# Causal scores of a head pair as two 64-row tiles, with the mask by rows and a GpSimd select

## The diff under test

A pair's two scores are made from 64 rows each, partitions 0 to 63 and 64 to 127, in both `max_scores` and `scores`; the zero half of the queries is gone, and `QS` has half its size. The rows that mask later tiles, and the keys of the same tile that are later than all of the core's own, now lie in both halves and are used by `scores` too. The triangle among the core's own 16 keys of a tile is cleared behind the exponential, by an `affine_select` on GpSimd for each diagonal block (16 partitions, 2 heads x 16 queries), and `values` waits for it. The scheduler's table is told of both. The mask of `max_scores` (L1880) stays.

```diff
-MASK_ROW = HALF_ROWS + MAX_ROW + 2
-ROWS = MASK_ROW + TPH
+SCORE_ROWS = MAX_ROW + 2
+ROWS = SCORE_ROWS + TPH
...
-        QS = cl([2, PAIRS, QUERIES], BF16)
+        QS = cl([PAIRS, QUERIES], BF16)
...
+        def diagonals(n):
+            hf, _, pieces, _ = CELLS[n]
+            return [at for _, kb, _, at in pieces if kb >= TPH * hf]
+
+        def masked_before(n):
+            return sum(bool(diagonals(k)) for k in range(n))
...
-                    parts=[("pe", 0.25 + 0.0008 * w), ("act", 0.05 + 0.00167 * w)])
-                add(("values", n), ("scores", n), ("e_v", TPH * hf + TPH - 1),
+                    parts=[("pe", 0.25 + 0.0004 * w), ("act", 0.05 + 0.00167 * w)])
+                if diagonals(n):
+                    add(("clear", n), ("scores", n), parts=[("pool", 0.2 * len(diagonals(n)))])
+                add(("values", n), ("scores", n), ("clear", n), ("e_v", TPH * hf + TPH - 1),
...
+            nothing = pool.to_reg(0.0)
+
+            def clear_later(n):
+                pool.wait_ge(s_p, n + 1)
+                for at in diagonals(n):
+                    x = pr[0:OWN, slot(n), :, at:at + OWN]
+                    last = v.affine_select(x, x, pattern=[[0, 2], [1, OWN]], compare_op=ALU.is_ge, fill=nothing, base=0,
+                                           channel_multiplier=-1)
+                last.then_inc(s_ok, 1)
...
 # max_scores
-                rows = MASK_ROW if diagonal < 0 else ROWS
+                rows = SCORE_ROWS if diagonal < 0 else ROWS
...
-                    last = mm(o[:, par, :], QS[0:rows, par, hp, P * hf:P * hf + P], KK[m][0:rows, hp, :],
-                              start=True, stop=(diagonal < 0), skip_group_check=True)
+                    r = slice(HALF_ROWS * par, HALF_ROWS * par + rows)
+                    last = mm(o[:, par, :], QS[r, hp, P * hf:P * hf + P], KK[m][r, hp, :], start=True,
+                              stop=(diagonal < 0), skip_group_check=True)
...
 # scores
-                    diagonal = kb >= TPH * hf
+                    rows = ROWS if kb >= TPH * hf else SCORE_ROWS
                     for par in range(2):
-                        last = mm(o[:, par, at:at + P - off],
-                                  KK[kb // TPC][0:MASK_ROW, hp, P * (kb % TPC):P * (kb % TPC) + P],
-                                  QS[0:MASK_ROW, par, hp, P * hf + off:P * hf + P], start=True, stop=not diagonal, skip_group_check=True)
-                    if diagonal:
-                        for par in range(2):
-                            r = slice(64 * par, 64 * par + OWN)
-                            last = mm(o[:, par, at:at + OWN], masks[r, DIAG:DIAG + P], masks[r, EYE:EYE + OWN],
-                                      start=False, stop=True, skip_group_check=True)
+                        r = slice(HALF_ROWS * par, HALF_ROWS * par + rows)
+                        last = mm(o[:, par, at:at + P - off], KK[kb // TPC][r, hp, P * (kb % TPC):P * (kb % TPC) + P],
+                                  QS[r, hp, P * hf + off:P * hf + P], start=True, stop=True, skip_group_check=True)
...
 # values
                 pe.wait_ge(s_p, n + 1)
+                if masked_before(n + 1) > masked_before(n):
+                    pe.wait_ge(s_ok, masked_before(n + 1))
```

More of the change, by code:

```diff
@@ L353, in build @@
         s_mq = [sem("mx_loaded_0"), sem("mx_loaded_1")]
-        s_st, s_p, s_av = sem("scores"), sem("probs"), sem("av")
+        s_st, s_p, s_ok, s_av = sem("scores"), sem("probs"), sem("later_keys_cleared"), sem("av")
         s_rd, s_on, s_og = sem("sums_inverted"), sem("o_normed"), sem("o_gelu")
@@ L696, in set_key_rows @@
                 sp.dma_start(KK[c][HALF_ROWS * par + MAX_ROW:HALF_ROWS * par + HALF_ROWS, :, :].bitcast(U16),
-                             A["c_key_rows"][c % (CHUNKS // HALVES), par].unsqueeze(1).to_broadcast([n, PAIRS, CH])
+                             A["c_key_rows"][c % (CHUNKS // HALVES), 1].unsqueeze(1).to_broadcast([n, PAIRS, CH])
                              ).then_inc(s_kk[c], 16)
@@ L704, in _ @@
                 for h in range(HALVES):
-                    sp.dma_start(QS[MASK_ROW:ROWS, par, :, P * h:P * h + P].bitcast(U16),
+                    sp.dma_start(QS[HALF_ROWS * par + SCORE_ROWS:HALF_ROWS * par + ROWS, :, P * h:P * h + P].bitcast(U16),
                                  A["c_query_rows"].unsqueeze(1).to_broadcast([TPH, PAIRS, P])
@@ L746, in store_queries @@
                 for par in range(2):
-                    sp.dma_start(QS[64 * par:64 * par + MAX_ROW, par, :, q],
+                    sp.dma_start(QS[64 * par:64 * par + MAX_ROW, :, q],
                                  scq[par, :, :, q].rearrange("k (r a) s -> (k r) a s", r=QD)).then_inc(s_qs[h], 16)
@@ L764, in load_maxima @@
                     r = 64 * par + MAX_ROW
-                    sp.dma_start(QS[r:r + 2, par, hp, P * hf:P * hf + P], mp[2 * h:2 * h + 2, k % 2, :]
+                    sp.dma_start(QS[r:r + 2, hp, P * hf:P * hf + P], mp[2 * h:2 * h + 2, k % 2, :]
                                  ).then_inc(s_mq[k % 2], 16)
@@ L813, in _ @@
                 v.memset(brow[k][0:1, :], 1.0).then_inc(s_one, 1)
-            v.memset(QS.rearrange("p a b c -> p (a b c)").bitcast(U32), 0).then_inc(s_zero, 1)
+            v.memset(QS.rearrange("p a b -> p (a b)").bitcast(U32), 0).then_inc(s_zero, 1)
             pool.wait_ge(s_set, 11)
@@ L909, in split_own @@
                 pool.wait_ge(s_qp, h + 1)
-            follow("pool", weights=weights, x_stats=lambda p: rstd(0, p + 1, 2 * (p % GROUPS)), x_quant=x_quantised, h_quant=h_quantised,
+            nothing = pool.to_reg(0.0)
[6 more added lines that the diff above has]
+                last.then_inc(s_ok, 1)
+            follow("pool", clear=clear_later, weights=weights, x_stats=lambda p: rstd(0, p + 1, 2 * (p % GROUPS)), x_quant=x_quantised, h_quant=h_quantised,
                    add_stats=lambda p: rstd(1 if p < GROUPS else 4, p % GROUPS + 1, 2 * (p % GROUPS)),
```

## The computation

```python
Q = _split_heads(x, H)
K = _split_heads(x @ Wk + bk, H)
V = _split_heads(x @ Wv + bv, H)
mask = jnp.where(causal, 0.0, -jnp.inf)
scores = jnp.einsum('bhqd,bhkd->bhqk', Q, K) + mask
attn = jax.nn.softmax(scores, axis=-1)
o = jnp.einsum('bhqk,bhkd->bhqd', attn, V)
return x + jax.nn.gelu(o, approximate=False) @ Wf + bf
```

## The kernel as it stood

| | before |
|---|---|
| median of 3 runs (lowest to highest) | 562.55 us (560.36 to 564.78) |
| profiled execution, slowest of 8 cores: span | 576.2 us (cores 560.3 to 576.2) |
| TensorE busy in the span (matmuls) | 501.9 us, 87% |
| VectorE, ScalarE, GpSimd busy | 375.1, 261.1, 237.3 us |
| scores, L1909 | 384 matmuls, median 217 ns |
| mask of the scores, L1915 | 256 matmuls, median 178 ns |
| maxima, L1873 and their mask L1880 | 96 and 64 matmuls, median 382 and 200 ns |
| values and sums, L1936 | 1536 matmuls, mean 284 ns |
| reduction to maxima, L1462 (VectorE) | 48, mean 1220 ns |
| exponentials, L1181 (ScalarE) | 40, mean 894 ns |
| power operation of 128x2, L791 (GpSimd) | 58, mean 705 ns |

### One profiled run, no edit

How to read it: one execution, slowest core, us unless ns; L and a number is a source line. 1 busy time by engine, 2 the same in 40 slices (tenths; PEclk the granted TensorE clock), 3 DMA queues, 4 the chain that set the end, 5 groups by cost and what they waited for, 6 DMA issues and landing times.

```text
span 576.2 us, 11143 instructions; the slowest of 8 cores (560.3 to 576.2 us)
## 1 busy us (share of the span) xinstructions
PE 501.9 (87%) x4239; PEld 352.4 (61%) x4239; DVE 375.1 (65%) x843; ACT 261.1 (45%) x539; POOL 237.3 (41%) x344
## 2 busy tenths in 40 slices
PE   0199779799999999999998699889899999999984
PEld 0144545455437777886887578756557745756873
DVE  1999788786334445889989896675583396365131
ACT  1133545454344147366676266765535212723431
POOL 4377564344400023547758659989714000000000
PEclk9998798788888788889999899999998597879885
DMA  8533000000000000000002000042341400000000
GB/s 213 135 91 29 2 0 1 1 0 1 1 0 1 2 0 1 1 1 1 1 2 37 1 2 0 1 83 56 56 84 24 94 8 1 4 2 3 3 2 9
DMA packets 19999, 13.73 MB, mean 24 GB/s; under 512 B 6426, under 2 KB 19050, under 8 KB 19948
## 3 DMA queue, kind: packets, MB, share of 16 engines
q1 hardware_dynamic: 18004, 12.49, 10.2%
q10 hardware_dynamic: 1944, 0.55, 0.5%
HBM read 10.78 MB, written 2.10 MB: 22 GB/s over the span
## 4 chain that ended last, share of the span: by engine, by line
PE 56%; DVE 24%; POOL 6%; issue 4%; DMA 4%; ACT 3%; SPq 1%; POOLq 0%; ACTq 0%; DVEq 0%
PE psum L1936 7%; PE psum L1909 5%; PE psum L1685 5%; PE psum L1634 4%; PE psum L1618 4%; PE psum L1873 4%; PE psum L1770 4%; PE psum L1568 3%; PE psum L1915 3%; DVE xn L1294 2%; DVE st L1268 2%; DVE arena L1380 2%; PE psum L1594 2%; DMA ident<-in_c_ident_dram 2%; PE psum L1755 2%
## 5 line engine op out<-in xcount | busy, mean ns | idle before, releaser
L791 POOL TENSOR_TENSOR rs<-ve,mhalf 128x2 f32<-128x2 f32 (+1 forms) x58 | 40.7, 705 | 212.9 <-DVE ve L1274 212.4
L1462 DVE TENSOR_REDUCE arena<-psum 128x2 f32<-128x1024 f32 x48 | 56.6, 1220 | 30.8 <-PE psum L1880 18.3
L1181 ACT ACTIVATE arena<-psum 128x1024 f32<-128x1024 f32 (+1 forms) x40 | 35.1, 894 | 54.7 <-PE psum L1915 31.1
L802 POOL TENSOR_TENSOR hv<-hv,hm 128x704 f32<-128x704 f32 x16 | 26.8, 1677 | 54.6 <-ACT hm L962 54.5
L1568 PE MATMUL psum<-WguT,xqT 128*128 128x352 f32 x128 | 45.3, 498 | 3.4 <-ACT xqT L976 1.2
L1936 PE MATMUL psum<-arena 128*32 128x128 f32 (+7 forms) x768 | 46.0, 284 | 0.0
L1936 PE MATMUL psum<-arena,ones 128*32 128x128 f32 (+7 forms) x768 | 45.7, 284 | 0.0
L1618 PE MATMUL psum<-arena 128*128 128x512 f32 x64 | 37.1, 720 | 8.6 <-DVE th L1308 8.4
L1909 PE MATMUL psum<-arena 114*128 114x128 bf16 (+7 forms) x384 | 42.1, 216 | 2.8 <-DVE arena L1462 1.9
L1936 PEld LDWEIGHTS psum<-arena 128*32 128x32 f32 x768 | 39.6, 132 | 5.0 <-issue 2.8
L1488 DVE RECIPROCAL arena<-psum 64x128 f32<-64x128 f32 x16 | 15.3, 956 | 41.8 <-PE psum L1936 41.5
(11 more groups left out here) (192 smaller groups left out, 1178.4 us busy)
## 6 DMA issues: line engine op xcount, KB each, us to landing
scr_key_parts<-arena SPq DMA_DIRECT2D x8, 192.0 KB, 3.2
arena<-scr_key_parts SPq DMA_DIRECT2D x8, 192.0 KB
X<-in_L_attn_src_dram SPq DMA_DIRECT2D x4, 256.0 KB, 7.2
arena<-in_c_key_rows_dram SPq DMA_DIRECT2D x8, 128.0 KB
arena<-scr_key_parts SPq DMA_DIRECT2D x8, 128.0 KB
arena<-in_L_attn_Wk_dram SPq DMA_DIRECT2D x1, 512.0 KB, 10.5
arena<-in_L_attn_Wq_dram SPq DMA_DIRECT2D x1, 512.0 KB, 10.1
arena<-in_L_attn_Wv_dram SPq DMA_DIRECT2D x1, 512.0 KB, 9.9
```

What stands on the lines that cost most here:

```text
L791: last = v.tensor_tensor(r, ve[:, u, t:t + tiles], mhalf[:, :].to_broadcast([P, tiles]), ALU.pow)
L802: me.wait(me.did(v.tensor_tensor(x, x, m, ALU.add)))
L1181: v.activation(pr[:, slot(n), :, 0:w], both(("scores", n))[0][:, :, 0:w], ACT.Exp).then_inc(s_p, 1)
L1462: v.tensor_reduce(MXP[:, hf, g, 2 * pp:2 * pp + 2, m], both(("max", hf, g, pp, m))[0], AX_X, ALU.max).then_inc(s_mxd, 1)
```

## On the chip

The edit saved 6.0% of the run time.

| | before | after |
|---|---|---|
| median of 4 runs each | 561.62 us | 531.76 us |
| ratio, with its 95% interval | | 0.940 (0.931 to 0.950) |
| profiled execution: span of the slowest core | 576.2 us | 526.3 us |
| TensorE busy in the span | 501.9 us | 425.6 us |
| GpSimd busy in the span | 237.3 us | 257.2 us |

The account below looks back on a forecast made before the run. TensorE was taken to bound the kernel where the change acts. Mask 15, scores 11 and maxima 4 us made 30 us gross; less 11 us, net 19 us off 562.5 gave 543 us, range 527 to 557.

Parts of the forecast that it names:

- the mask matmuls: Mask matmuls behind the scores of 128 diagonal blocks: removing them was to save 15 us of the chain of waits.
- The 64-row tiles: A pair's two matmuls run side by side on TensorE: 11 us off for scores, 4 of a possible 8 for maxima.
- The selects: 128 selects on GpSimd between exponential and values, 0.20 us each, 1.2 us for a cell of six, mostly hidden.
- took 11 us back: Deducted from the 30 us gross for select waits at a half's last cell, filler before 470 us and TensorE clock.
- The clock: Waiting may cost TensorE granted clock (0.76 granted before 470 us); no separate size, part of the 11 us deducted.

## Review

### Why the prediction was right in its direction and short in its size

- **Faster, and in the range: yes.** 543 us with 527 to 557 was forecast, 19 us off; 531.76 us were measured, 30 us off, a ratio of 0.940 (0.931 to 0.950). TensorE did bound the attention before, busy in 110.7 of the 114 us between the first score and the last, and is busy in 61.5 of 82.6 us after.
- **The main cause, which the prediction did not see.** It priced the mask matmuls at their own share of the chain of waits, 15 us. Taking them away alone, with the selects in their place, took 26 us off (575.83 to 550.17 us). But they need not go: with all 256 kept and only made to span 128 rows instead of 16, beside scores over 114, the kernel took 550.04 instead of 576.88 us, 27 us off and a ratio of 0.953 (0.946 to 0.960). And with the masks still over 16 rows, but all of them behind the scores of their cell, it took 549.79 us. What cost the time was that TensorE changed between matmuls over nearly all rows and over 16 rows, twice for each of 128 blocks: six blocks took 1.81 us with the change and 0.80 us without. At 0.17 us for each of 128 blocks this is an estimated 22 us of TensorE's time. The row of the mask shows only the half of this that lies behind the mask's start; the other half stands in the scores' row, which the prediction read as the scores' own work. The Trainium skill, "TensorEngine Tiling (Array Packing)", section "Key Properties", states that changing the tiling mode drains TensorE. The trace agrees: the weights of a mask over 16 rows are loaded 0.22 us behind the start of its scores, those of a mask over 128 rows 0.06 us behind it.
- **The 64-row tiles: over-rated on the path.** They were put at 11 us for the scores and 4 for the maxima. Alone, with the masks of 16 rows still between them, they took 10 us off (575.83 to 565.93 us), and on top of the masks' removal 5 us (550.17 to 544.94 us, both in the same order of the attention and on one chip). That pairs run side by side was right: ten diagonal blocks start within 0.43 us from 64 rows and 0.68 us from all rows.
- **Where the tiles' gain went.** With the masks over all rows TensorE was still busy 80.5 of 90.1 us between the first score and the last; with the whole change 62.3 of 83.1. So 18 us of TensorE time bought 7 us there. VectorE's reductions to maxima took over the chain of waits: 7 us of it in the kernel before, 24 us with the masks over all rows (20.2% of 116.7 us), 31 us with the whole change. With each reduction cut to half its columns the kernel took 538.10 instead of 544.85 us, so they bound a part of it.
- **The selects: priced right, and their wait over-rated.** 0.20 us was forecast for one and 0.203 measured, 21.6 us of busy time in all on an engine that did little else then. Without them the kernel took 544.80 us, 0.946 of the kernel before beside it, and with them 544.85 us, 0.944 on another chip. The prediction took 11 us back for waits for the selects, for filler and for the clock; no wait for the selects can be seen in these times.
- **The new order of the attention: nothing.** In the order that the scheduler makes from the old cost of a score cell, the changed kernel took 544.94 us, also 0.946 of the kernel before. The prediction did not count it.
- **The clock: no loss against the kernel before, and not settled.** The prediction feared that waiting would lower TensorE's clock. In the attention the kernel before was granted 0.81 to 0.91 on its cores, the changed one 0.85 to 0.88. The two kernels with the masks over all rows and with the select alone had more, 0.94 to 0.96 and 0.92 to 0.94, and in them TensorE waited less (busy 80.5 of 90.1 and 76.3 of 89.0 us, against 62.3 of 83.1 with the whole change); whether the waiting lowered the clock was not tested. The change of rows bears on it too: with 64-row tiles and masks over 16 rows the cores had 0.73 to 0.78, with the masks over 64 rows 0.88 to 0.90, and the 1536 matmuls of the values, the same in both, took 48.9 and 38.8 us of TensorE's time. So part of what the change of rows costs is paid in clock; how much of the 27 us was not separated.

The step that failed is the mis-sized term of the mask: 15 us forecast, 26 measured with it taken away alone. That the time still fell into the range is in part luck, as the misses had opposite signs: the mask gave 11 us more than forecast, the tiles on top of it 10 us less (5 for 15), and the 11 us taken back did not come on top, which turns 19 us into the 31 us measured beside the experiments (575.83 to 544.94 us).

### What to carry to other kernels

Where small matmuls alternate with large ones, let them span the same rows of the array as their neighbours before you try to do without them: here the zeros in the other rows cost less than the change (masks over 128 rows beside scores over 114, or 64 beside 50). Read the start-to-start time of such a block and compare it with a run of the large matmuls alone; here the time behind the small one's start showed only half of what it cost. And once TensorE is relieved, look for the engine whose work did not change, here VectorE with 56 us of work, 37 us of it reductions to maxima, in a stretch that shrank from 114 to 83 us.

### What the runs showed of the hardware

- A change between a matmul over 114 rows and one over 16 rows cost about 0.085 us at a granted clock of 0.93 and 1.00 (0.30 us for a block with two changes, 0.13 without), and between 64-row tiles and 16 rows about as much: (0.26 - 0.08) / 2 = 0.09 us.
- A pair of mask matmuls over 128 or 64 rows takes little between scores of like rows: 0.05 us from its start to the next score beside scores over 114 rows, 0.03 us beside 64-row tiles. Over 16 rows it was 0.12 us between scores over 114 rows, but 0.04 us a pair where twelve such matmuls stood together (0.24 us).
- GpSimd's affine_select of 16 partitions by 32 fp32 elements took 203 ns in the median, 202 to 211 over 128 of them.
- In one execution of the changed kernel two cores of one die, 4 and 5, were granted 0.97 and 0.99 of TensorE's clock from 100 to 250 us and the six others 0.83, with the same instructions; their spans were 526.4 and 522.1 us against 536.7 to 542.9. Profiles of two kernels are best compared from a common mark behind such a stretch.
